# Second attention: the transposing product of the next maxima moved ahead of a scores product, its rows copied one exponential earlier

## The diff under test

`maxima(p + 1)` in the first pair of each group is called after the third piece of the context and ahead of the pair's second `pass1`; before it was called after the third tile. On ScalarE the rows of the next pair's maxima are copied after the exponential of tile 1 instead of tile 2 in the first pair of a group (`ROWS_AFTER[0]`); in the second pair nothing changes.

```diff
@@ -294,7 +294,7 @@
-        ROWS_AFTER = (2, 1)
+        ROWS_AFTER = (1, 1)
@@ -894,11 +894,11 @@
                 if g == 0:
                     spread_queries1(1)
                 context(g - 1, 2)
+                maxima(p + 1)
                 pass1(2 * (p + 2) + 1)
                 tile(p, 2)
                 if g == 0:
                     spread_keys1(2)
-                maxima(p + 1)
                 context(g - 1, 3)
                 tile(p, 3)
```

## The computation

```python
# x is (4, 512, 128), the first layer's output
def attention(x, w_qkv, b_qkv, w_o, b_o):
    qkv = x @ w_qkv + b_qkv                    # 16 heads, dh = 8
    scores = einsum("bqhd,bkhd->bhqk", q, k) / sqrt(dh)
    probs = softmax(scores, axis=-1)           # over 512 keys
    ctx = einsum("bhqk,bkhd->bqhd", probs, v).reshape(B, T, D)
    return ctx @ w_o + b_o
h = x + attention(layer_norm(x, ln1_w, ln1_b), w_qkv, b_qkv, w_o, b_o)
out = h + moe_ff(layer_norm(h, ln2_w, ln2_b), ...)   # 8 experts, top 2
```

## Where the time went without the edit

| what | value |
|---|---|
| time, median of 3 runs | 153.67 us (153.19 to 153.73) |
| time of the profiled execution | 153.84 us |
| its span on the slowest core | 151.9 us |
| TensorE busy | 120.9 us (80%) |
| VectorE busy | 84.4 us (56%) |
| ScalarE busy | 82.9 us (55%) |
| GpSimd busy | 43.9 us (29%) |

### Profiler output for the unedited kernel

The page is one execution under the profiler, slowest core; times in us unless marked ns, Lnnn a source line. Parts: engine busy times, 40 slices in busy tenths (PEclk is TensorE's granted clock), DMA queues, the critical chain, the costliest instruction groups (busy, mean ns, idle before and its releaser), DMA issues.

```text
span 151.9 us, 4548 instructions; the slowest of 8 cores (150.1 to 151.9 us)
## 1 busy us (share of the span) xinstructions
PE 120.9 (80%) x1604; PEld 81.3 (54%) x1614; DVE 84.4 (56%) x223; ACT 82.9 (55%) x171; POOL 43.9 (29%) x76
## 2 busy tenths in 40 slices
PE   5957676968088379798998999998767989999970
PEld 5526662728065346364653344433233879999970
DVE  1489787981547861727693677772131465333353
ACT  3066697781333671254578877789312654555551
POOL 7200247667990029197112111210010000000000
PEclk9999999999857755999999999999987999999997
DMA  3942930345100002003149910000000000000001
GB/s 105 227 136 41 365 153 2 39 58 162 28 4 4 4 2 63 0 0 107 53 141 290 311 50 0 4 0 0 0 6 0 0 0 4 2 0 0 0 2 35
DMA packets 8703, 9.11 MB, mean 60 GB/s; under 512 B 4618, under 2 KB 7306, under 8 KB 8170
## 3 DMA queue, kind: packets, MB, share of 16 engines
q1 hardware_dynamic: 8538, 8.71, 19.7%
q10 hardware_dynamic: 144, 0.13, 0.3%
HBM read 7.85 MB, written 0.98 MB: 58 GB/s over the span
## 4 chain that ended last, share of the span: by engine, by line
PE 58%; ACT 16%; issue 13%; DVE 10%; DVEq 1%; ACTq 0%
PE ps L965 8%; PE ps L950 8%; PE ps L800 5%; PE ps L537 5%; PE ps L785 5%; PE ps L758 4%; PE ps L668 4%; PE ps L844 2%; ACT M L1029 2%; PE ps L570 2%; PE ps L707 2%; ACT probs L1172 2%; ACT M L1020 1%; PE ps L683 1%; PE ps L542 1%
## 5 line engine op out<-in xcount | busy, mean ns | idle before, releaser
L1489 DVE TENSOR_REDUCE neg_max<-ps 128x2 f32<-128x1024 f32 x16 | 19.2, 1222 | 7.3 <-PE ps L758 6.6
L1172 ACT ACTIVATE probs<-ps 128x512 f32<-128x512 f32 x32 | 18.5, 596 | 4.0 <-PE ps L785 3.0
L1198 ACT ACTIVATE Z<-ps,late_sb 128x256 f32<-128x256 f32 x32 | 13.1, 475 | 10.9 <-PE ps L950 10.7
L965 PEld LDWEIGHTS ps<-w_sb,Z 128*128 128x128 f32 x128 | 15.3, 192 | 1.2 <-issue 0.9
L965 PE MATMUL ps<-w_sb,Z 128*128 128x128 f32 x128 | 15.5, 276 | 0.5 <-ACT Z L1198 0.5
L950 PE MATMUL ps<-M,w_sb 128*128 128x256 f32 x64 | 15.1, 381 | 0.0
L537 PE MATMUL ps<-idle 128*128 128x512 bf16 x37 | 13.6, 514 | 1.7 <-issue 1.6
L1585 DVE SCALAR_TENSOR_TENSOR sq<-ps,weight,sq 128x128 f32<-128x128 f32 x16 | 5.5, 350 | 13.2 <-PE ps L965 13.2
L785 PE MATMUL ps<-Qs,states 128*128 128x256 bf16 x64 | 11.8, 274 | 0.9 <-ACT Qs L1160 0.3
L950 PEld LDWEIGHTS ps<-M,w_sb 128*128 128x128 f32 x64 | 11.6, 191 | 1.3
L800 PE MATMUL ps<-probs,Qblk 128*32 128x256 f32 x128 | 10.0, 390 | 0.0
(11 more groups left out here) (218 smaller groups left out, 234.5 us busy)
## 6 DMA issues: line engine op xcount, KB each, us to landing
w_sb<-w SPq DMA_DIRECT2D x4, 1024.0 KB, 8.6
states<-k_scratch SPq DMA_DIRECT2D x2, 288.0 KB
Z<-b SPq DMA_DIRECT2D x1, 512.0 KB, 5.2
k_scratch<-U SPq DMA_DIRECT2D x3, 128.0 KB
Qs<-q_scratch SPq DMA_DIRECT2D x2, 144.0 KB
late_sb<-late SPq DMA_DIRECT2D x1, 283.0 KB, 5.0
xT_sb<-xT SPq DMA_DIRECT2D x1, 256.0 KB, 3.2
x<-x_rows SPq DMA_DIRECT2D x1, 256.0 KB, 4.1
```

The lines of the kernel that those rows point to most:

```text
L965: mm = nc.tensor.matmul(ps[:, down_banks(x)[q], 0:P], hidden[:, x % 2, f, q * P:(q + 1) * P], w2[:, x, f, :], start=f == 0, stop=f == FF_B ...
L1172: nc.scalar.activation(probs[:, g % 2, k, j:j + 2, :].rearrange("p j t -> p (j t)"), ps[:, TILE_BANKS[k % 2], :], ACT.Exp).then_inc(s_prob ...
L1198: nc.scalar.activation(hidden[:, x % 2, f, :], ps[:, bank, c:c + OWN], ACT.Gelu_apprx_tanh, bias=late[:, n:n + 1]).then_inc(s_gelu, 1)
L1489: nc.vector.tensor_reduce(neg_max[:, p % 2, j * NQ:(j + 1) * NQ], ps[:, 2 * (u % 2):2 * (u % 2) + 2, :], AX, ALU.max, negate=True).then_in ...
```

## A guess before measuring

TensorE was taken to work almost without a break, in a loop with VectorE. Group losses of 0.3 + 0.4 + 0.4 + 0.3 = 1.4 us, less 0.2 us for saved waits, gave 154.9 us, between 154.0 and 155.5 us.

## Timing with the edit

Slower: a run takes 0.72% more time than it did.

The changed kernel takes 154.43 us (median of 11 runs, 153.94 to 155.51) against 153.54 us for the kernel before, measured again beside it. The ratio is 1.0072, with a 95% interval of 1.0054 to 1.0090: 0.7% slower, about 1.1 us (0.8 to 1.4 us by the interval). One of the eleven runs of the kernel before, at 163.63 us, fell in a slower state of the chip, and every ratio in this text is of the fast runs alone, so it can differ a little from the quotient of the two medians. The forecast was 154.9 us, between 154.0 and 155.5.

A forecast was written before the change was run, and what follows sets the result against it.

The forecast's parts named there:

- the terms of the first and the last group: Moved product on TensorE waits for GpSimd's split, holding the work behind it: estimates of 0.3 us (first) and 0.4 us (last).
- the step that the delay of the scores product goes through in full: Later scores product delays VectorE's maximum, context copy and transposes: about 0.3 us in each of the second and third groups.
- the waits for the split in the second and third groups: Moved product on TensorE waits for GpSimd's split of the maxima: about 0.1 us more, forecast in the third group only.
- the savings of the earlier rows: Waits saved by the earlier copied rows and the earlier fourth exponential: 0.2 us taken off the sum.
- The strongest way to the other side: Rows wait holds the next pair, context copy has slack: three groups win about 0.25 us each, time 152.9 us.

## Looking back

### Why the prediction was right in the total, and where its sum was wrong

The loop works through four groups of four heads, each as two pairs. The moved product transposes the parts of the row maxima that GpSimd has split them into; ScalarE then copies the result as three rows into the queries of the next pair.

The main cause: the moved product stands ahead of work on TensorE that does not need it, and its input, GpSimd's split of the maxima, is not ready there. In the changed kernel the moved product waits for that split in the first, third and last groups; it starts at 79.71, 95.89 and 103.53 us, each time about 0.25 us after the split ends. In the second and third groups the unmoved product of the second pair waits for its split as well, 0.09 us each: that split ends 0.20 us later, because the maximum that it splits follows the delayed scores product. With the split made about half a microsecond shorter (its third part left out), the changed order took 153.47 us, a ratio of 1.0002 (0.9987 to 1.0016) to the kernel before, and the old order with the same split 153.63 us, a ratio of 0.9999 (0.9981 to 1.0018); in the loop over groups the stretch was 32.38 and 32.46 us, against 33.57 us as changed. So the loss of 0.7%, 1.1 us, is the wait for a split that ends too late, to within about 0.2 us by the times and 0.1 us by the traces.

Right: the forecast that the time would be slower, by 1.2 us to 154.9; it was 1.0072 times that of before, 154.43 us, and the traces show 1.10 us more in the loop over groups.

Right in mechanism and size: the terms of the first and the last group. The forecast gave them 0.3 and 0.4 us, as waits for the split that now hold the work behind them too. The traces show 0.29 us (8.47 to 8.76) and 0.39 us (9.44 to 9.83), and with the move kept out of these two groups both parts were back at 8.47 and 9.43 us. Both terms were estimates without a sum behind them, so that they came out within 0.01 us is in part luck.

Wrong: the step that the delay of the scores product goes through in full, by way of VectorE's maximum, the context copy behind it and the transposes to tokens, at about 0.3 us in each of the second and third groups. The delay itself was put at the length of the moved product, 0.33 us from a row that holds three of its four instructions; it was 0.21 us. And the step read the 0.33 us from the end of VectorE's copy of the context (98.03) to the transposes of that copy on TensorE (98.36) as the transposes' wait for the copy. It was not: in the changed kernel, and with the shortened split, the transposes start 0.15 us after the copy ends (98.47 to 98.62, 98.03 to 98.18). Before, what held them was the next pair's first tile, just ahead of them on TensorE, and that tile waited for the copied rows (97.89 to 98.15). With the product moved and the rows copied at the old place the same picture came back: rows to 98.23, tile at 98.48, transposes at 98.70, again 0.33 us after the copy (98.37). So there were 0.18 us of slack in front of the transposes, and the earlier rows opened it. Moving the product costs 0.21 us at the scores product, and the earlier rows give back 0.18 and 0.06 us behind it. With the shortened split the second and third groups take 7.25 us against 7.28: there the insertion costs nothing. The second group lost 0.06 us, not 0.3, and that is 0.09 us of wait at its second pair less these 0.03 us. So the delay of the maximum does go through, but by the next split and its product, and 0.09 us of it, not by the transposes in full.

Mis-sized: the waits for the split in the second and third groups. The forecast gave 0.1 us, in the third group alone, since it took the place of the scores product (95.77, 0.57 us behind the piece of the context) as the moment at which TensorE could start the moved product. With the split ready it starts 0.46 us behind that piece; with the split late it started 0.76 us behind it. The wait is 0.30 us. The forecast had no term for the 0.09 us at each of the two second pairs. The third group's 0.36 us is 0.30 + 0.09 - 0.03. And the savings of the earlier rows, for which 0.2 us were taken off at the end, are 0.24 us in each of the two groups.

The errors nearly cancelled. For the second and third groups the forecast had 0.6 us for the delay, 0.1 for the wait and 0.2 off for savings, together 0.5 us; measured are 0.42 for the delay, 0.48 for the waits and 0.48 off, together 0.42 us. That the total came within 0.1 us of the traces is luck in this part.

The strongest way to the other side in the forecast was that the wait for the rows holds the next pair and that the context copy has slack, worth 0.25 us in each of three groups. Half of it was true, the wait and the slack; the gain was not, since it is used up by the inserted product. Even with the shortened split the stretch of 32.46 us became only 32.38 us.

That the rows are copied earlier on ScalarE is no part of the loss. With the product moved and the rows left behind ScalarE's third exponential of the pair the kernel took 155.39 us, a ratio of 1.0112 (1.0075 to 1.0150), and the stretch 34.38 us against 33.57.

What stays open: with the move in the second and third groups alone the timed ratio was 1.0053 (1.0027 to 1.0079), where the trace shows only 0.40 us (0.26%) in this stretch. The rest, if there is one, lies outside it, in a part that took 41.9 to 44.5 us from core to core in that trace.

### What to carry to other kernels

Before a product is moved up in an engine's order, look up when its input is ready, add the time that passes from the end of the input's producer to the product's start (0.25 us here, from GpSimd to TensorE), and compare the sum with the moment at which the engine would reach it in the new place; everything behind it inherits what is missing. Look at the products that were not moved too: here the input of one of them came 0.20 us later by the move, and it lost 0.09 us. Do this for each repetition of the loop: here the same move cost 0.29, 0.06, 0.36 and 0.39 us in four groups.

A gap between a producer's end and a consumer's start shows a wait only if it is as short as that pair ever gets; 0.33 us where another run has 0.15 us means that something else held the consumer. And when two orders are to be told apart by a few tenths, differences of start times inside the trace can resolve what the time of a run hardly does: here the loop over the groups repeated within 0.1 us on eight cores.

### What the runs showed of the hardware that was not expected

A small product whose input is ready cost less here than its row says: the four instructions of the moved product are 0.38 us as a row, but with the shortened split they delayed the scores product behind them by only 0.21 us. TensorE was busy for 7.09 of 7.30 us between 89.40 and 96.70 us of the kernel before, and with the split short enough the move still made the second and third groups no longer (7.25 us against 7.28). The Trainium skill, in "Trainium Kernel Development and Optimization", section "Performance Expectations", calls matmul busy time a bad metric for how close a kernel is to its bound, because matmuls are pipelined; this trace agrees, since 97% busy hid a wait of about 0.2 us for the rows that the order could trade: before, the next pair's first tile starts 0.65 us after the scores product ahead of it (97.50 to 98.15), and 0.43 us where the rows were early (97.32 to 97.75).
